# Windowed attention followed by a mixture of experts on 8 cores: projections cut into halves and spread over the attention steps, weights loaded in the order of heads, three first expert slices loaded later

## The chip, the cores and the metric

The kernel runs on 8 cores of one Trainium2 chip, one program on all of them, each with its own 2048 tokens. A core has a tensor engine (PE), a vector engine (DVE), a scalar engine (ACT), GpSimd (POOL) and a sync engine (SP), which work through their own instruction streams and wait for each other by semaphores. The metric is the device time of the slowest core in microseconds (us).

## The reference

```python
# x: (2, 8192, 1024), 16 heads of 64, windows of 128 tokens
qkv = x @ w_qkv                                  # projections q, k, v
k_ctx, v_ctx = ...                               # keys and values of windows n-1, n, n+1 (384 tokens)
scores = einsum('bhnqe,bhnke->bhnqk', q * 64**-0.5, k_ctx); scores = where(valid, scores, -1e9)
x = layernorm(x + softmax(scores) @ v_ctx)
gate = softmax(x @ Wg + bg); top 2 of 8 experts, their weights normalized to sum 1
h = gelu(x @ W1[e] + b1[e]); y = h @ W2[e] + b2[e]        # 1024 -> 4096 -> 1024
x = layernorm(x + sum over the two experts of weight * y)
```

## The kernel before

A core computes 2048 tokens, which are 16 windows of 128, and reads one more window on either side. It has three stages.

**Attention.** The tokens (with the borders) are nine chunks `c` of 256. A step `n` of 128 is one window `w = n // 8` and one pair of heads `p = n % 8`. For a step the tensor engine multiplies queries with keys (`scores(n)`, L502, and L507 for the mask in the first and the last window), the vector engine takes the maximum (`maxima(n)`, L748), the scalar engine exponentiates two heads (`exps(n)`, L647), the tensor engine transposes (`turn(n)`, L517), the scalar engine copies out (`move(n)`, L655), and the tensor engine multiplies with the values (`values(n)`, L532). After four steps the vector engine divides by the sums (`scale`, L756 and L760), GpSimd adds the residual (L356), the vector engine takes the moments (L768). After eight, GpSimd normalizes the window (L366), the result is transposed (item "x") and multiplied with the gate's weights (item "g").

The tensor engine runs its stream in the order in which it is written: in iteration `it` it does `scores(it + 2)`, then the items of `STEPS[it]`, then `turn(it + 1)`, then `values(it)`. The vector engine does `scale` (every fourth iteration, ahead of the maxima), `maxima(it + 2)`, the evictions of the items of `STEPS[it]`, and `moments` (every fourth). The items ("fills") are projections: ("k", c, j), ("q", c, j) and ("v", c, i, half), each a sum over eight pieces of the 1024 inputs, accumulated in one of two PSUM banks `ps_f` and moved to SBUF by the vector engine (L721, L727, L733). A "k" or "q" item makes 256 of the 1024 outputs of a chunk, as two runs of eight matmuls with 256 columns, and a "v" item makes 512 outputs of half a chunk, as eight matmuls with 512 columns. So a chunk has 4 + 4 + 4 items. `FIRST` is the list of items that stand ahead of `scores(0)`: all of k and v of chunks 0 and 1, and two of q, 18 in all. `STEPS` is made by `step_fill()`: one item in each of steps 0 to 11, two in each of steps 12 to 14, then from step 16 on 12 items in 16 steps, and x and g in steps of their own. No projection stands in steps 111 to 127.

**Routing.** Short operations that depend on each other, mostly on the vector engine, choose experts and sort tokens into 39 blocks of 128 (until `xid`, L879).

**Experts.** A block `b` and a slice `s` of its expert's weights (8 slices) are a unit; `UNITS` is the order: (0,0) (0,1) (1,0) (0,2) (1,1) (0,3) (2,0) (1,2) (0,4) (2,1) ... For each unit the tensor engine does `first_product` (L590) and `second_product` (L601) from `slot[s]`, one of eight 2 MB weight slots. After unit `n` GpSimd issues the load of slice `s` for block `b + 1` (L449, an indirect DMA whose rows are out of bounds, and so skipped, where the expert is the same).

GpSimd issues every load that converts float32 to bfloat16, all on one software queue: at the start the chunks of x, the q, k, v weights, the constants; within the steps further chunks and `first_expert(s)` (L349), the load of slice `s` for block 0. Slots 3, 4 and 5 hold the k, q and v weights in the attention, and slot 7 holds the keys, so that these four are loaded when their tenant is done: 3, 4 and 5 at step 112, and 7 after the last scores.

Of the kernel before, what the change touches and what calls it, by code (L numbers as in the profile page):

```python
# [33 lines left out]
def first_fill():  # L34

    out = []
    for j in range(4):
        out += [("k", 0, j, 0), ("k", 1, j, 0)]
    for half in range(2):
        out += [("v", c, i, half) for c in range(2) for i in range(2)]  # L40
    out += [("q", 0, 0, 0), ("q", 0, 1, 0)]
    return out


def chunk_fill(c):
    return ([("k", c, j, 0) for j in range(4)] + [("v", c, i, half) for i in range(2) for half in range(2)]
            + [("q", c, j, 0) for j in range(4)])


def step_fill():  # L50


    steps = [[] for _ in range(NP)]
# [4 lines left out]
    todo = [("q", 0, 2, 0), ("q", 0, 3, 0)] + [("q", 1, j, 0) for j in range(4)]  # L58
    todo += chunk_fill(2)[:4] + chunk_fill(2)[4:]
    at = 0  # L60
    for item in todo:
        while len(steps[at]) >= (1 if at < 12 else 2):
            at += 1
        steps[at].append(item)
        if at >= 12:
            at += 0
    for c in range(3, NCK):
        at = 16 * (c - 2)
        for item in chunk_fill(c):
            while steps[at]:  # L70
                at += 1
            steps[at].append(item)
# [41 lines left out]
def build_nc():  # L114
# [213 lines left out]
    def gpsimd_program(e):  # L328
# [13 lines left out]
        for half in range(2):  # L342
            e.dma_start(out=slot[5][:, 4096 * half:4096 * (half + 1)], in_=wvd[half]).then_inc(wv_in[half], 16)
        for j in range(4):
            e.dma_start(out=slot[4][:, 2048 * j:2048 * (j + 1)], in_=wqd[j]).then_inc(wq_in[j], 16)
            if j == 0:
                x_chunk(2)
# [21 lines left out]
        for it in range(NP):  # L369
# [67 lines left out]
        rows(1)  # L437
        e.wait_ge(wid_done, 1)
        nxt = 2
        for n, (b, s) in enumerate(UNITS):  # L440
# [3 lines left out]
            last_moves(n)  # L444
            if b + 1 < NBLK:
# [12 lines left out]
    def tensor_program(t):  # L458
        def fill(f):
# [710 lines left out]
```

## Time and profile before

| | |
|---|---|
| median of 3 runs | 1681.8 us (1680.6 to 1849.46) |
| the profiled execution | 1685.15 us, span of its slowest core 1683.6 us |
| spans of the cores | 1643.6 to 1683.6 us |
| mean granted clock of the tensor engine | 0.950 to 0.954 |
| busy: PE, DVE, ACT, POOL | 88%, 51%, 37%, 31% of the span |
| chain that ended last | PE 74%, DMA 12%, DVE 4%, issue 4%, ACT 4% |
| attention's first scores, last turn | 57.0 us, 388.6 us |
| first expert matmul | 426.5 us |

The profile is of one execution and one core, the slowest. Shares of busy time are means over three stages that have different limits, so a question about one stage has to be put to that stage. "Idle before" is the time in which an engine had nothing running ahead of an instruction, with what released it.

### The profile page before, as it was taken

How to read it: one execution, taken by the hardware profiler on the slowest of the kernel's cores; microseconds unless marked ns; L12 is line 12 of the kernel's file. 1: busy time of each engine (PE TensorE's matmuls, PEld its weight loads, DVE VectorE, ACT ScalarE, POOL GpSimd, SP SyncE). 2: the span in 40 equal slices, each digit the busy share in tenths (PEclk: the TensorE clock that was granted, in tenths of full speed). 3: DMA queues.
4: the chain of work that ended last, by engine and by line, in shares of the span. 5: the costliest groups of instructions: out<-in, count | busy, mean ns of one | idle time of the engine just before them, and what ended most of it. 6: DMA issues, size and time to landing. Idle time of an engine off the chain costs nothing.

```text
span 1683.6 us, 43719 instructions; the slowest of 8 cores (1643.6 to 1683.6 us)
## 1 busy us (share of the span) xinstructions
PE 1480.5 (88%) x16473; PEld 1083.9 (64%) x16473; DVE 856.9 (51%) x1498; ACT 630.3 (37%) x1939; POOL 518.7 (31%) x487
## 2 busy tenths in 40 slices
PE   4899899873799997997997999999999789999981
PEld 3676666652677775775775777777767566676650
DVE  1577777766344643343343344444445446456654
ACT  0467777772233332332332233333323223233331
POOL 2033333231232322232222223332344334444331
PEclk9999999975899999999999999999999889999995
DMA  9634532166106779779679777777978998822233
GB/s 168 118 67 110 110 91 52 39 122 117 33 14 133 162 148 185 154 157 185 142 151 175 148 150 151 145 144 142 162 175 199 183 220 174 190 86 81 86 127 112
DMA packets 70265, 223.41 MB, mean 133 GB/s; under 512 B 40176, under 2 KB 40688, under 8 KB 61616
## 3 DMA queue, kind: packets, MB, share of 16 engines
q0 software_dynamic: 59408, 187.37, 57.8%
q1 hardware_dynamic: 10656, 33.25, 5.5%
q8 instruction: 139, 2.28, 0.5%
q14 instruction: 62, 0.51, 0.1%
HBM read 1391.51 MB, written 33.03 MB: 846 GB/s over the span
## 4 chain that ended last, share of the span: by engine, by line
PE 74%; DMA 12%; DVE 4%; issue 4%; ACT 4%; POOL 1%; another core or an unknown queue 0%; DVEq 0%; ACTq 0%; POOLq 0%; SPq 0%
PE ps_h L590 31%; PE ps_y L601 30%; DMA w<-wf,wid 8%; PE ps_f L473 6%; DMA wA<-wq 3%; ACT probs L647 2%; PE ps_f L478 2%; PE ps_t L517 2%; DVE nmax L748 2%; ACT pT L655 1%; PE ps_s L502 1%; PE ps_x L578 1%; PE ps_av L532 1%; DVE hotr L872 0%
## 5 line engine op out<-in xcount | busy, mean ns | idle before, releaser
L687 ACT ACTIVATE hT<-ps_h,b1s 128x128 bf16<-128x128 f32 x1248 | 356.6, 368 | 806.6 <-PE ps_h L590 731.9
L933 DVE TENSOR_TENSOR y_acc<-ps_y,y_acc 128x512 f32<-128x512 f32 x546 | 372.9, 690 | 532.8 <-PE ps_y L601 508.7
L590 PE MATMUL ps_h<-xb,w 128*128 128x128 bf16 x6240 | 396.8, 223 | 66.3 <-DMA w<-wf,wid 54.5
L590 PEld LDWEIGHTS ps_h<-xb,w 128*128 128x128 bf16 x6240 | 376.0, 100 | 109.1 <-issue 75.3
L601 PE MATMUL ps_y<-w,hT 128*128 128x512 bf16 x1560 | 371.4, 381 | 4.2 <-issue 2.9
L449 POOL DMA_INDIRECT w<-wf,wid x190 | 189.7, 998 | 507.1 <-PE ps_y L601 356.1
L590 PEld LDWEIGHTS ps_h<-xb,wA 128*128 128x128 bf16 x3744 | 220.1, 98 | 31.4 <-issue 4.5
L601 PEld LDWEIGHTS ps_y<-w,hT 128*128 128x128 bf16 x1560 | 144.9, 98 | 145.6 <-issue 9.2
L590 PE MATMUL ps_h<-xb,wA 128*128 128x128 bf16 x3744 | 230.1, 220 | 2.7 <-issue 2.5
L601 PE MATMUL ps_y<-wA,hT 128*128 128x512 bf16 x936 | 226.0, 384 | 2.2 <-DVE y_acc L933 1.5
L449 POOL DMA_INDIRECT wA<-wf,wid x114 | 112.8, 990 | 264.6 <-PE ps_y L601 259.7
L647 ACT ACTIVATE probs<-ps_s,nmax 128x384 bf16<-128x384 f32 x256 | 146.4, 577 | 73.0 <-DVE nmax L748 71.5
L473 PE MATMUL ps_f<-xt_s,wA 128*128 128x256 bf16 (+1 forms) x1152 | 134.9, 273 | 19.8 <-DMA wA<-wk 17.8
L601 PEld LDWEIGHTS ps_y<-wA,hT 128*128 128x128 bf16 x936 | 87.6, 99 | 88.8 <-issue 8.4
L748 DVE TENSOR_REDUCE nmax<-ps_s 128x2 f32<-128x768 f32 x128 | 121.9, 953 | 28.2 <-PE ps_s L507 11.1
L473 PEld LDWEIGHTS ps_f<-xt_s,wA 128*128 128x128 bf16 x1152 | 105.4, 100 | 44.2 <-issue 31.8
L356 POOL TENSOR_TENSOR xpre<-xpre,attn 128x512 f32<-128x512 f32 x31 | 39.2, 1264 | 217.8 <-DVE attn L760 217.8
L655 ACT COPY pT<-ps_t 128x768 bf16<-128x768 bf16 x128 | 102.0, 797 | 4.8 <-PE ps_t L517 4.8
L517 PE MATMUL ps_t<-cb_s,probs 128*128 128x128 bf16 x768 | 67.9, 228 | 40.7 <-ACT pT L655 37.0
L933 DVE TENSOR_TENSOR y_acc<-ps_y,w 128x512 f32<-128x512 f32 x78 | 53.5, 691 | 93.7 <-PE ps_y L601 86.4
L517 PEld LDWEIGHTS ps_t<-cb_s,probs 128*128 128x128 bf16 x768 | 53.4, 101 | 57.1 <-issue 49.4
L478 PE MATMUL ps_f<-wA,xt_s 128*128 128x512 bf16 x288 | 67.0, 380 | 3.0 <-DMA wA<-wv 3.0
(160 smaller groups left out, 854.3 us busy)
## 6 DMA issues: line engine op xcount, KB each, us to landing
yrows<-y_acc SPq DMA_DIRECT2D x39, 512.0 KB
xpre<-xr SPq DMA_DIRECT2D x16, 512.0 KB, 4.4
w<-wf POOLq DMA_DIRECT2D x4, 2048.0 KB
wA<-wf POOLq DMA_DIRECT2D x3, 2048.0 KB
xt_s<-xT POOLq DMA_DIRECT2D x9, 512.0 KB, 5.5
x1rows<-x1b SPq DMA_DIRECT2D x16, 256.0 KB, 2.2
w<-wf,wid POOLq DMA_INDIRECT x190
w<-wf POOLq DMA_DIRECT2D x1, 2304.0 KB
```

The lines of the kernel that those rows point to most:

```text
L356: e.tensor_tensor(out=xpre[:, w % 3, 512 * half:512 * half + 512], in0=xpre[:, w % 3, 512 * half:512 * half + 512], in1=attn[:, hb % 2, :] ...
L449: e.indirect_dma_start(out=slot[s], out_offset=None, in_=wfd[s], in_offset=bass.IndirectOffsetOnAxis(ap=wid[:, b + 1:b + 2], axis=0), boun ...
L473: mm = t.matmul(bank[:, 256 * i:256 * i + c1 - c0], wt[:, a, dc, 128 * i:128 * i + 128], xt_s[:, c % 3, dc, c0:c1], start=(dc == 0), stop= ...
L478: mm = t.matmul(bank[:], xt_s[:, c % 3, dc, 128 * a:128 * a + 128], wv_s[:, half, dc, :], start=(dc == 0), stop=(dc == 7))
L517: mm = t.transpose(ps_t[:, 384 * a + 128 * j:384 * a + 128 * j + 128], probs[:, n % 3, a, 128 * j:128 * j + 128], I_b)
L590: mm = t.matmul(ps_h[n % 2][:, fc, :], slot[s][:, 512 * dc + 128 * fc:512 * dc + 128 * fc + 128], xb[:, b % RX, dc, :], start=(dc == 0), s ...
L601: mm = t.matmul(ps_y[:, 2 * (n % 2) + dh, :], hT[:, n % 3, fc, :], slot[s][:, 4096 + 1024 * fc + 512 * dh:4096 + 1024 * fc + 512 * dh + 51 ...
L647: s.activation(out=probs[:, n % 3, a, :], in_=ps_s[:, 2 * (n % 2) + a, 0:384], func=AF.Exp, bias=nmax[:, n % 4, a:a + 1], scale=1.0, accum ...
L655: s.copy(out=pT[:, n % 3].rearrange("p a k -> p (a k)"), in_=ps_t[:, 0:768]).then_inc(pt_kept, 1)
L687: a = s.activation(out=hT[:, n % 3, fc, :], in_=ps_h[n % 2][:, fc, :], func=AF.Gelu, bias=b1s[:, b % RB, 4 * sl + fc:4 * sl + fc + 1])
L748: v.reduce_max(out=nmax[:, n % 4, :], in_=ps_s[:, 2 * (n % 2):2 * (n % 2) + 2, 0:384], axis=AX.X, negate=True).then_inc(max_done, 1)
L933: v.tensor_tensor(out=acc, in0=ps_y[:, 2 * (n % 2) + dh, :], in1=acc if s else slot[0][:, SLW + 512 * dh:SLW + 512 * dh + 512], op=ALU.add ...
```

## The change

Projections are cut in halves. An item of k or q now makes 128 outputs (one pair of heads, `p` from 0 to 7) with eight matmuls of 256 columns, and an item of v 256 outputs of 128 tokens. A chunk has 8 + 8 + 8 items. Scores wait for the item of their own pair, and values for the quarter of v that they read.

`FIRST` keeps 18 items, now halves: for pairs 0 to 3 k of chunks 0 and 1 and q of chunk 0, and the first two quarters of v of three windows. `EARLY` puts the same for the other pairs and quarters into steps 0 to 3 (3, 3, 6 and 6 items). All later items have a due step, computed from the scores or values that read them, and `step_fill()` places them backwards from it: two a step below step 16, from there one in even steps and two in odd ones. The last projection stands in step 123. Items x and g come one step later.

The initial loads are in the order k0, x1, q0, v0, constants, k1, q1, k2, q2, v1, k3, q3, wg, x2 behind x0. Of the expert slices, slot 3 is loaded at step 116, slot 4 at step 123, slot 5 after the first two gathers `rows(0)` and `rows(1)`, and slot 7 ahead of the reload of unit 4.

```diff
-def first_fill():
-    for j in range(4):
-        out += [("k", 0, j, 0), ("k", 1, j, 0)]
-    for half in range(2):
-        out += [("v", c, i, half) for c in range(2) for i in range(2)]
-    out += [("q", 0, 0, 0), ("q", 0, 1, 0)]
+def first_pair(p):
+    return [("k", 0, p, 0), ("k", 1, p, 0), ("q", 0, p, 0)]
+def first_quarter(r):
+    return [("v", 0, r, 0), ("v", 0, r, 1), ("v", 1, r, 0)]
+FIRST = first_pair(0) + first_pair(1) + first_quarter(0) + first_quarter(1) + first_pair(2) + first_pair(3)
+EARLY = [first_pair(4), first_pair(5), first_quarter(2) + first_quarter(3), first_pair(6) + first_pair(7)]
+def due():
+    for c in range(1, NCK):
+        for p in range(8):
+            if c > 1:
+                out.append((16 * (c - 1) + p - 5, "k", c, p, 0))
+            out.append((16 * (c - 1) + 8 + p - 4, "q", c, p, 0))
+        for i in range(1 if c == 1 else 0, 2):
+            out += [(16 * (c - 1) + 8 * i + 2 * r - 3, "v", c, r, i) for r in range(4)]
 def step_fill():
+    for at, kind, c, p, i in reversed(due()):
+        while len(steps[at]) >= (2 if at < 16 else 1 + at % 2):
+            at -= 1
+        steps[at].insert(0, (kind, c, p, i))
-        for kind, at in (("x", 8 * w + 15), ("g", 8 * w + 17)):
+        for kind, at in (("x", 8 * w + 16), ("g", 8 * w + 18)):
...
-            if it == NP - 16:
-                e.wait_ge(fill_done, max(FILL_AT[f] for f in FILL if f[0] in "kvq") + 1)
-                for s in (3, 4, 5):
-                    first_expert(s)
-        e.wait_ge(sc_done, NP)
-        first_expert(7)
+            if it == NP - 12:
+                e.wait_ge(fill_done, max(FILL_AT[f] for f in FILL if f[0] == "k") + 1)
+                first_expert(3)
+            if it == NP - 5:
+                e.wait_ge(fill_done, max(FILL_AT[f] for f in FILL if f[0] == "q") + 1)
+                first_expert(4)
...
         rows(1)
+        e.wait_ge(fill_done, max(FILL_AT[f] for f in FILL if f[0] == "v") + 1)
+        first_expert(5)
...
             last_moves(n)
+            if n == 4:
+                e.wait_ge(sc_done, NP)
+                first_expert(7)
...
-                for i in range(2):
-                    for dc in range(8):
-                        mm = t.matmul(bank[:, 256 * i:256 * i + c1 - c0], wt[:, a, dc, 128 * i:128 * i + 128],
-                                      xt_s[:, c % 3, dc, c0:c1], start=(dc == 0), stop=(dc == 7))
+                for dc in range(8):
+                    mm = t.matmul(bank[:, 0:c1 - c0], wt[:, a // 2, dc, 128 * (a % 2):128 * (a % 2) + 128],
+                                  xt_s[:, c % 3, dc, c0:c1], start=(dc == 0), stop=(dc == 7))
...
-            t.wait_ge(fill_kept, max(FILL_AT["k", (w + 2) // 2, p // 2, 0], FILL_AT["q", c, p // 2, 0]) + 1)
+            t.wait_ge(fill_kept, max(FILL_AT["k", (w + 2) // 2, p, 0], FILL_AT["q", c, p, 0]) + 1)
```

The order of the instructions shows the change at three places. The first is the start of the tensor engine's stream; `ps_f<-xt_s,wA` are k and q items, `ps_f<-wA,xt_s` v items, `ps_s` scores, `ps_t` a turn. Before:

```order
L473 MATMUL ps_f<-xt_s,wA 128x256 x128
L478 MATMUL ps_f<-wA,xt_s 128x512 x64
L473 MATMUL ps_f<-xt_s,wA 128x128 x32
L502 MATMUL ps_s<-w,q_s 128x384 x2
L507 MATMUL ps_s<-mask_s,onek 128x384 x2
```

And of the change, up to the same scores:

```order
L490 MATMUL ps_f<-xt_s,wA 128x256 x16
L490 MATMUL ps_f<-xt_s,wA 128x128 x8
L490 MATMUL ps_f<-xt_s,wA 128x256 x16
L490 MATMUL ps_f<-xt_s,wA 128x128 x8
L495 MATMUL ps_f<-wA,xt_s 128x256 x48
L490 MATMUL ps_f<-xt_s,wA 128x256 x16
L490 MATMUL ps_f<-xt_s,wA 128x128 x8
L490 MATMUL ps_f<-xt_s,wA 128x256 x16
L490 MATMUL ps_f<-xt_s,wA 128x128 x8
L521 MATMUL ps_s<-w,q_s 128x384 x2
L526 MATMUL ps_s<-mask_s,onek 128x384 x2
```

The work ahead of the first scores went from 17 to 8 units of a full item (16 matmuls of 256 columns). The second place is the vector engine in two iterations of the attention, the first with a `scale` at its head (`nmax` is the maximum, `q_s` and `v_s` are evictions, BN_STATS the moments). Before, iterations 28 and 29:

```order
L756 RECIPROCAL lrcp<-lsum 128x8
L760 TENSOR_TENSOR attn<-ps_av,lrcp 128x512
L748 TENSOR_REDUCE nmax<-ps_s 128x2
L727 TENSOR_SCALAR q_s<-ps_f 128x512
L748 TENSOR_REDUCE nmax<-ps_s 128x2
L727 TENSOR_SCALAR q_s<-ps_f 128x512
L768 BN_STATS bst<-xpre 128x6
```

And of the change, iterations 20 and 21:

```order
L774 RECIPROCAL lrcp<-lsum 128x8
L778 TENSOR_TENSOR attn<-ps_av,lrcp 128x512
L766 TENSOR_REDUCE nmax<-ps_s 128x2
L745 TENSOR_SCALAR q_s<-ps_f 128x256
L766 TENSOR_REDUCE nmax<-ps_s 128x2
L750 CAST v_s<-ps_f 128x256
L745 TENSOR_SCALAR q_s<-ps_f 128x256
L786 BN_STATS bst<-xpre 128x6
```

Each iteration had one eviction of 512 columns, and has one or two of 256. The third place is GpSimd's stream from the last steps of the attention to the first expert reloads (`xg` is a gather for `rows`, `wA` slots 3 to 5, `w` the other slots). Before:

```order
L349 DMA wA<-wf 128x8192 x3
L356 TENSOR_TENSOR xpre<-xpre,attn 128x512
L366 TENSOR_SCALAR x1b<-xpre,mv 128x1024
L356 TENSOR_TENSOR xpre<-xpre,attn 128x512 x2
L366 TENSOR_SCALAR x1b<-xpre,mv 128x1024
L349 DMA w<-wf 128x8192
L391 DMA xg<-x1rows,xid 128x1024 x4
L449 DMA w<-wf,wid 128x9216
```

And of the change:

```order
L404 DMA xg<-x1rows,xid 128x1024 x2
L362 DMA wA<-wf 128x8192
L404 DMA xg<-x1rows,xid 128x1024 x2
L467 DMA w<-wf,wid 128x9216
L467 DMA w<-wf,wid 128x8192
L467 DMA w<-wf,wid 128x9216
L467 DMA w<-wf,wid 128x8192
L404 DMA xg<-x1rows,xid 128x1024
L362 DMA w<-wf 128x8192
L467 DMA w<-wf,wid 128x8192
```

Two loads of 2 MB have moved behind the first gathers, one ahead of the first reload and one ahead of the fifth.

## Rows read from the trace of the kernel before

**Rows 1.** Busy time by window: PE, PEld, DVE, ACT, POOL, granted clock, DMA, GB/s.
```profile
180.00:220.00 40.00, 36.42 (x412) 27.27 (x411) 30.30 (x46) 30.82 (x84) 13.69 (x8) 1.00 0.50 107
...
366.00:389.00 23.00, 15.21 (x158) 9.75 (x157) 11.34 (x17) 16.84 (x45) 8.43 (x5) 0.65 1.01 166
```

**Rows 2.** Timeline of PE's start: start us, us, instruction, idle before, releaser.
```profile
15.27 3.57 PE L473 MATMUL ps_f<-xt_s,wA 128*128 128x256 bf16 x16 [15.27 <-DMA wA<-wk]
...
19.42 2.62 PE L473 MATMUL ps_f<-xt_s,wA 128*128 128x256 bf16 x16 [0.58 <-DMA xt_s<-xT]
...
24.56 12.18 PE L473 MATMUL ps_f<-xt_s,wA 128*128 128x256 bf16 x96 [2.51 <-DMA wA<-wk]
...
39.77 13.97 PE L478 MATMUL ps_f<-wA,xt_s 128*128 128x512 bf16 x64 [3.04 <-DMA wA<-wv]
...
56.03 1.05 PE L473 MATMUL ps_f<-xt_s,wA 128*128 128x128 bf16 x16 [1.39 <-DMA wA<-wq]
```

**Rows 3.** Timeline of PE: turn(0), turn(4) and turn(127) of the attention.
```profile
61.34 0.49 PE L517 MATMUL ps_t<-cb_s,probs 128*128 128x128 bf16 x6 [3.50 <-ACT probs L647]
...
72.17 0.50 PE L517 MATMUL ps_t<-cb_s,probs 128*128 128x128 bf16 x6
...
388.55 0.80 PE L517 MATMUL ps_t<-cb_s,probs 128*128 128x128 bf16 x6 [1.46 <-ACT pT L655]
```

**Rows 4.** Timeline of PE: one step with a full projection.
```profile
162.63 1.90 PE L478 MATMUL ps_f<-wA,xt_s 128*128 128x512 bf16 x8
...
164.37 0.50 PE L517 MATMUL ps_t<-cb_s,probs 128*128 128x128 bf16 x6
...
165.25 1.90 PE L478 MATMUL ps_f<-wA,xt_s 128*128 128x512 bf16 x8
```

**Rows 5.** Timeline of three engines: steps with a small projection, turn(108) to turn(111).
```profile
340.64 0.50 PE L517 MATMUL ps_t<-cb_s,probs 128*128 128x128 bf16 x6
...
341.86 0.69 DVE L760 TENSOR_TENSOR attn<-ps_av,lrcp 128x512 f32<-128x512 f32 x1 [0.17 <-DVE lrcp L756]
...
342.47 0.95 DVE L748 TENSOR_REDUCE nmax<-ps_s 128x2 f32<-128x768 f32 x1
...
343.15 0.49 PE L517 MATMUL ps_t<-cb_s,probs 128*128 128x128 bf16 x6 [0.57 <-ACT pT L655]
343.33 0.41 DVE L727 TENSOR_SCALAR q_s<-ps_f 128x256 bf16<-128x256 f32 x1
...
343.56 0.58 ACT L647 ACTIVATE probs<-ps_s,nmax 128x384 bf16<-128x384 f32 x1 [0.56 <-DVE nmax L748]
...
345.38 0.59 ACT L647 ACTIVATE probs<-ps_s,nmax 128x384 bf16<-128x384 f32 x1
...
345.63 0.50 PE L517 MATMUL ps_t<-cb_s,probs 128*128 128x128 bf16 x6 [0.52 <-ACT pT L655]
...
347.46 0.50 PE L517 MATMUL ps_t<-cb_s,probs 128*128 128x128 bf16 x6
```

**Rows 6.** Groups by form, 108 to 331 us: busy us, mean ns, idle before.
```profile
L721 DVE CAST w<-ps_f 128x512 bf16<-128x512 f32 x24 | 16.6, 692 | 12.5 <-PE ps_f L473 11.8
```

**Rows 7.** Timeline of POOL, then of PE, at the first expert units.
```profile
421.49 1.03 POOL L391 DMA_INDIRECT xg<-x1rows,xid  x1 [0.27 <-issue]
...
436.25 0.99 POOL L449 DMA_INDIRECT w<-wf,wid  x1 [7.59 <-DVE y_acc L933]
...
453.25 0.99 POOL L449 DMA_INDIRECT w<-wf,wid  x1 [2.13 <-PE ps_y L601]
454.51 1.00 POOL L391 DMA_INDIRECT xg<-x1rows,xid  x1 [0.27 <-issue]
456.91 0.99 POOL L449 DMA_INDIRECT w<-wf,wid  x1 [1.40 <-PE ps_y L601]
...
438.73 3.57 PE L590 MATMUL ps_h<-xb,w 128*128 128x128 bf16 x32 [4.05 <-DMA w<-wf,wid]
...
466.82 1.95 PE L590 MATMUL ps_h<-xb,w 128*128 128x128 bf16 x32
```

More of the change, by code:

```diff
@@ L31 @@
 RY, RX, RB = 6, 6, 8
-def first_fill():
-    out = []
-    for j in range(4):
-        out += [("k", 0, j, 0), ("k", 1, j, 0)]
-    for half in range(2):
-        out += [("v", c, i, half) for c in range(2) for i in range(2)]
-    out += [("q", 0, 0, 0), ("q", 0, 1, 0)]
[L42 to L47, printed above, removed]
-def step_fill():
-    steps = [[] for _ in range(NP)]
+def first_pair(p):
+    return [("k", 0, p, 0), ("k", 1, p, 0), ("q", 0, p, 0)]
@@ new lines, in first_quarter @@
+def first_quarter(r):
[3 more added lines that the diff above has]
+def due():
+    out = []
+    for c in range(1, NCK):
[5 more added lines that the diff above has]
+            out += [(16 * (c - 1) + 8 * i + 2 * r - 3, "v", c, r, i) for r in range(4)]
+    return sorted(out)
@@ L54, in step_fill @@
+def step_fill():
+    steps = [list(row) for row in EARLY] + [[] for _ in range(NP - len(EARLY))]
+    for at, kind, c, p, i in reversed(due()):
+        while len(steps[at]) >= (2 if at < 16 else 1 + at % 2):
+            at -= 1
+        assert at >= len(EARLY)
+        steps[at].insert(0, (kind, c, p, i))
     for w in range(NW):
-        for kind, at in (("x", 8 * w + 15), ("g", 8 * w + 17)):
+        for kind, at in (("x", 8 * w + 16), ("g", 8 * w + 18)):
             if at < NP:
                 steps[at].append((kind, w, 0, 0))
-    todo = [("q", 0, 2, 0), ("q", 0, 3, 0)] + [("q", 1, j, 0) for j in range(4)]
@@ L59, in step_fill @@
[L59 to L72, printed above, removed]
     return steps
-FIRST = first_fill()
 STEPS = step_fill()
-LAST = [(kind, w, 0, 0) for w in range(NW) for kind, at in (("x", 8 * w + 15), ("g", 8 * w + 17)) if at >= NP]
+LAST = [(kind, w, 0, 0) for w in range(NW) for kind, at in (("x", 8 * w + 16), ("g", 8 * w + 18)) if at >= NP]
@@ L332, in x_chunk, with k_weights, q_weights, v_weights @@
             e.dma_start(out=xt_s[:, c % 3].rearrange("p c t -> p (c t)"), in_=xTd[c]).then_inc(xt_in[c % 3], 16)
+        def k_weights(j):
+            e.dma_start(out=slot[3][:, 2048 * j:2048 * (j + 1)], in_=wkd[j]).then_inc(wk_in[j], 16)
+        def q_weights(j):
+            e.dma_start(out=slot[4][:, 2048 * j:2048 * (j + 1)], in_=wqd[j]).then_inc(wq_in[j], 16)
+        def v_weights(half):
+            e.dma_start(out=slot[5][:, 4096 * half:4096 * (half + 1)], in_=wvd[half]).then_inc(wv_in[half], 16)
         x_chunk(0)
-        e.dma_start(out=slot[3][:, 0:2048], in_=wkd[0]).then_inc(wk_in[0], 16)
+        k_weights(0)
         x_chunk(1)
-        for j in range(1, 4):
-            e.dma_start(out=slot[3][:, 2048 * j:2048 * (j + 1)], in_=wkd[j]).then_inc(wk_in[j], 16)
+        q_weights(0)
+        v_weights(0)
         e.dma_start(out=cb[:], in_=cbd).then_inc(cb_in, 16)
         e.dma_start(out=mask_s[:].rearrange("p a k -> p (a k)"), in_=maskd).then_inc(mask_in, 16)
-        e.dma_start(out=wg_s[:].rearrange("p c e -> p (c e)"), in_=wgd).then_inc(wg_in, 16)
[L342 to L347, printed above, removed]
+        k_weights(1)
+        q_weights(1)
+        k_weights(2)
+        q_weights(2)
+        v_weights(1)
+        k_weights(3)
+        q_weights(3)
+        e.dma_start(out=wg_s[:].rearrange("p c e -> p (c e)"), in_=wgd).then_inc(wg_in, 16)
+        x_chunk(2)
         def first_expert(s):
@@ L523, in values @@
             t.wait_ge(pt_kept, n + 1)
-            if n % 4 == 0:
-                if n:
-                    t.wait_ge(nrm_done, n // 4)
-                t.wait_ge(fill_kept, FILL_AT["v", (w + 2) // 2, (w + 2) % 2, p // 4] + 1)
+            if n % 4 == 0 and n:
+                t.wait_ge(nrm_done, n // 4)
+            if n % 2 == 0:
+                t.wait_ge(fill_kept, FILL_AT["v", (w + 2) // 2, p // 2, (w + 2) % 2] + 1)
             for a in range(2):
@@ L720, in fill @@
                     v.wait_ge(sc_done, 16 * c - 32)
-                v.tensor_copy(out=k_s[:, 2 * a:2 * a + 2, 256 * (c % 3):256 * (c % 3) + 256],
-                              in_=bank.ap().rearrange("p (i t) -> p i t", i=2)).then_inc(fill_kept, 1)
+                v.tensor_copy(out=k_s[:, a, 256 * (c % 3):256 * (c % 3) + 256], in_=bank[:, 0:256]
+                              ).then_inc(fill_kept, 1)
             elif kind == "q":
@@ L732, in fill @@
                     v.wait_ge(av_done, 16 * c - 32)
-                v.tensor_copy(out=v_s[:, c % 3, a, 512 * half:512 * half + 512], in_=bank[:]).then_inc(fill_kept, 1)
+                v.tensor_copy(out=v_s[:, c % 3, half, 256 * a:256 * a + 256], in_=bank[:, 0:256]
+                              ).then_inc(fill_kept, 1)
             elif kind == "x":
```

14 lines of the change are left out of this document (7 added, 7 removed).

## The prediction

> **What bounds the kernel now.** I read the busy time by window first, since the change touches the attention and the first expert units only. In the middle of the attention PE is busy 36.42 of 40 us at full clock, DVE 30.30, ACT 30.82 [rows 1]. The reader is to see that PE leads there and that two engines stand close behind. In the last stretch PE is busy 15.21 of 23 us at a granted clock of 0.65 (it has no projections left), and still a step is not shorter.
>
> The timeline of PE gives a step with a full projection: projection to projection 165.25 - 162.63 = 2.62 us, of which the projection is 164.37 - 162.63 = 1.74 and all the rest (turn, values, scores) 0.88 [rows 4]. PE doesn't wait in it: it is the bound.
>
> Steps with a small projection show what binds when PE has less to do. The last q items have 16 matmuls of 128 columns, half of the work of a full item, so PE has 0.88 + 0.87 = 1.75 us of work. Yet turn(109) and turn(110) wait for ACT, and the four turns stand at 340.64, 343.15, 345.63, 347.46 [rows 5]. Odd and even steps form two loops that run through PE, DVE and ACT: turn(n), values, scores, maximum, exponentials, copy, turn(n + 2). The free one takes 347.46 - 343.15 = 4.31 us for two steps. The other, in which `scale` stands ahead of the maximum on DVE (the division at 341.86, so that the maximum starts only at 342.47), takes 345.63 - 340.64 = 4.99.
>
> At the start PE waits for loads: k weights until 15.27 and 24.56, v until 39.77, q until 56.03, and turn(0) comes at 61.34 [rows 2, 3]. PE's work there is small against that; the load queue is the bound.
>
> **The start.** The loads land in the order of issue, and their pace can be read off: from 24.56 to 39.77 came two k slices (0.5 MB each), the constants (0.3) and half of v (1.0), so 2.3 MB in 15.2 us, 6.6 us a MB; from 39.77 to 56.03 came 2.5 MB at 6.5 [rows 2]. In the new order q0 takes the place of k1 at 24.5, and then v0 lands at 31.1, the constants at 33, k1 36.4, q1 39.7, k2 43.0, q2 46.3, v1 52.9, k3 56.2, q3 59.5. Ahead of the scores PE has six v halves from 31.1 on: two of them at the low clock (16 matmuls of 256 columns took 3.57 us after an idle stretch [rows 2]), four at 0.87, to 38.2. Pair 2 then needs q1, and with pair 3 ends at 42.6. From the last projection to turn(0) it was 61.34 - 57.08 = 4.3 us [rows 2, 3], so turn(0) comes at 46.9 instead of 61.3.
>
> Much of that lead is given back, since steps 0 to 3 now hold 18 halves. Step 0: 3.6 + 0.45 at the low clock; step 1: 2.2; step 2: 6 x 0.87 = 5.2, its weights there at 52.9; step 3: 4.4, its weights there at 59.5. With about 1.2 us of other work in each (the mask adds to 0.88), and 1 us to the first of them, turn(4) comes at 67.5 instead of 72.17 [rows 3]: **4.7 us gained**.
>
> **The steps.** The matmuls stay the same in sum, but what is left of them is laid evenly: 176 halves in steps 4 to 123. PE needs 0.88 + 0.87 = 1.75 in an even step and 0.88 + 1.74 = 2.62 in an odd one, 4.37 for two, against a loop of 4.31, or 4.99 where `scale` is in it. `scale` falls into every second pass of the even loop. The shortest round of four steps is 4.99 (even loop) + 1.75 + 2.62 (PE) = 9.36 us, and in every second of them x and g add 0.3 to PE's part: 9.5, so 2.38 a step. Two evictions in a step with moments or the two small ACT operations of a window may push it a little; I take 2.39. A lower end is 4.99 + 4.31 = 9.30, which is 2.33 a step, and the upper end is 2.48, halfway to the 2.62 of rows 4, if slips of the two loops add up.
>
> Before, turn(4) to turn(127) took 388.55 - 72.17 = 316.4 us for 123 steps, 2.57 each [rows 3]. After, 123 x 2.39 = 294.0, and 1.7 for the masks of the first and the last window: 295.7. **20.7 us gained**, 28 at the lower end and 10 at the upper. The low clock of the last steps goes too, since projections now stand there; that is in the sum.
>
> Twice as many evictions cost DVE 24 x 0.41 - 12 x 0.69 = 1.6 us in 16 steps [rows 5, 6], 0.10 a step. DVE had 30.30 / 40 x 2.57 = 1.95 us of work a step, and gets 2.05, less than 2.39, so I cost it at nothing; if it isn't hidden it is 12 us, a rival below. The Trainium skill (VectorE: DVE Perf Modes, The TRN2 errata) says that an instruction of the vector engine pays a fixed part whatever its size, and advises operands of 512 elements or more, which speaks against halves. The trace agrees with the fixed part: half of the columns take 0.41 of 0.69 us. By rule and row alike the price is the 0.10 us a step above; whether it is paid depends on the loop.
>
> **The tail of the attention.** The last window's x item now stands behind x and g of the window before, whose copies on DVE come after the last moments: one more copy of 0.69 us in DVE's chain less what it hides, **0.6 us lost**. Slots 3 and 4 load during the last 12 steps, 2 MB at 166 GB/s [rows 1] or 12.6 us each, and are done before the gathers. GpSimd's wait at step 123 is for a projection that PE does before the values that the next residual needs; it costs nothing. Routing is a serial chain, unchanged.
>
> **The expert units.** Slots 5 and 7 now load behind the gathers, on the queue of the reloads. Slot 5 is issued right behind the gather of 421.49, lands about 13 us later, at 436, and two gathers follow. The reload for unit 2 was issued at 436.25 and PE waited 4.05 us for it, until 438.73 [rows 7]. It would land near 441: **2 us lost**. The load of slot 7 is issued behind the gather of 454.51 and lands near 469. Behind it is the reload of 456.91, for unit 9, whose matmuls started at 466.82 without a wait [rows 7]: it lands near 470.3, **3.5 us lost**. The bounds are 0 and two full loads, 25 us. Unit 12 (slot 5) and unit 21 (slot 7) come long after their loads. The Trainium skill (DMA: Bandwidth & Descriptors, Queues, rings and completion order) says that within a ring descriptors are consumed in the order in which they came. Rows 2 agree, since weights land in the order of issue; the 5.5 us rest on rows alone.
>
> **Sum.** -4.7 - 20.7 + 0.6 + 5.5 = -19.3 us against the profiled execution's 1685.15 (span 1683.6 and 1.5 around it), so 1665.9; it is 3.3 above the median of 1681.8, and for the median I predict **1662.5**.
>
> **Rivals.** (1) The loops run at their floor and the late loads are hidden: 2.33 a step gives 28 us, nothing is lost to the loads: -4.7 - 28 + 0.6 = -32, 1650 in the median. For it: the loop of rows 5. Against it: PE's own 4.37 and the queue.
> (2) The smaller evictions are paid in the loop, as the rule of the VectorE page would have it: a half that ends late stands ahead of the next maximum on DVE. At 0.10 us a step that is 12 us back: 1675. For it: DVE would be 86% busy in a step. Against it: in rows 5 the eviction at 343.33 is over before the scores that the next maximum needs.
> (3) Slower: both late loads are exposed in full. Each is 12.6 us, and after such a wait PE runs at the low clock (a first product took 3.57 us at 438.73, and 1.95 at 466.82 [rows 7]), 1.6 each: 28.4 us lost where the rest gains 24.8, so 1685. It decides when over 24.8 us are exposed. For it: the next reload sits right behind each load. Against it: the first has most of its time before PE asks for the reload, the second 11 us.
> (4) The evening out does nothing, because a step with two halves costs 2.62 and one with one half is held at 2.48 as in rows 5: a step of 2.55 gains 2.5 us; with the start and the losses, 1681.
>
> **How the numbers follow.** The forecast (1655 to 1670) 0.62, rival (1) 0.14, (2) 0.12, (3) 0.07, (4) 0.05. The range 1648 to 1678 takes in (1) and (2) and leaves out (3), (4) and the far edge of (1). 2% is 33.6 us, about what a measurement of this kernel can tell from no change. Faster by over that needs 1648 or less: 0.12, from the edge of (1). Slower by over 2% needs 34 us lost on top of all gains: 0.03.
>
> **What would show it.** turn(0) near 47 and turn(4) near 67.5; steps in the middle that alternate and average 2.39, with PE over 90% busy; a granted clock of 1.00 until step 123; turn(127) near 363; a wait of some 6 us ahead of unit 2 and one of 3 to 4 us ahead of unit 9, for a reload. A mean step of 2.5 or more, or PE waiting for evictions, would make the prediction wrong.

## The result, and the profile after

The changed kernel takes 0.9953 of the time of the kernel before (95% interval 0.9931 to 0.9975), which is 7.9 us less than 1687.7 us, the median of the kernel before beside it. The prediction had 19.3 us less. The profiled execution took 1674.62 us, with a span of 1673.1 (before 1683.6); the slowest core is core 1 in both, so stages can be set side by side.

Busy time by window, after: the middle of the attention, and a stretch in its last steps (columns as in [rows 1]).

```profile
180.00:220.00 40.00, 37.80 (x456) 30.64 (x454) 32.25 (x60) 30.83 (x84) 13.65 (x8) 1.00 0.48 108
350.00:372.00 22.00, 17.72 (x246) 12.80 (x244) 15.86 (x30) 18.27 (x52) 10.27 (x7) 1.00 0.78 154
```

PE went from 36.42 to 37.80 us of 40, and the clock stays at 1.00 to the end, where [rows 1] had 0.65. So the work was laid evenly, as it was meant. Now PE's start, and turn(0), turn(4) and turn(127), against [rows 2, 3]:

```profile
15.09 1.87 PE L490 MATMUL ps_f<-xt_s,wA 128*128 128x256 bf16 x8 [15.09 <-DMA wA<-wk]
...
24.66 5.28 PE L490 MATMUL ps_f<-xt_s,wA 128*128 128x128 bf16 x32 [2.77 <-DMA wA<-wq]
31.16 5.92 PE L495 MATMUL ps_f<-wA,xt_s 128*128 128x256 bf16 x48 [1.23 <-DMA wA<-wv]
...
39.31 3.19 PE L490 MATMUL ps_f<-xt_s,wA 128*128 128x128 bf16 x32 [0.30 <-DMA wA<-wq]
...
46.75 0.50 PE L536 MATMUL ps_t<-cb_s,probs 128*128 128x128 bf16 x6 [3.50 <-ACT probs L665]
...
67.70 0.50 PE L536 MATMUL ps_t<-cb_s,probs 128*128 128x128 bf16 x6
...
372.78 0.49 PE L536 MATMUL ps_t<-cb_s,probs 128*128 128x128 bf16 x6 [1.15 <-ACT pT L673]
```

The start came as forecast: v0 at 31.16, turn(0) at 46.75, turn(4) at 67.70 instead of 72.17. Between turn(4) and turn(127) lie 305.1 us, 2.48 a step, where the prediction had 295.7. Most of the miss is there.

The steps go in rounds of four. From turn(32) on they take 2.21, 3.01, 1.96 and 3.10 us (10.28) where x and g stand, and 2.13, 2.87, 1.82 and 2.63 (9.45) where they don't. The prediction had 9.66 and 9.36. The timeline of PE and DVE shows a round with x and g, from its first even step:

```profile
138.51 0.20 DVE L774 RECIPROCAL lrcp<-lsum 128x8 f32<-128x8 f32 x1
138.54 1.05 PE L490 MATMUL ps_f<-xt_s,wA 128*128 128x256 bf16 x8
138.89 0.69 DVE L778 TENSOR_TENSOR attn<-ps_av,lrcp 128x512 f32<-128x512 f32 x1 [0.17 <-DVE lrcp L774]
139.43 0.61 PE L501 MATMUL ps_f<-cb_s,x1b 128*128 128x128 bf16 x8
139.50 0.95 DVE L766 TENSOR_REDUCE nmax<-ps_s 128x2 f32<-128x768 f32 x1
...
140.36 0.41 DVE L739 CAST w<-ps_f 128x256 bf16<-128x256 f32 x1
140.48 0.34 PE L521 MATMUL ps_s<-w,q_s 64*128 64x256 bf16 x4
...
141.13 1.03 PE L490 MATMUL ps_f<-xt_s,wA 128*128 128x256 bf16 x8 [0.31 <-DVE w L739]
...
144.55 0.96 DVE L766 TENSOR_REDUCE nmax<-ps_s 128x2 f32<-128x768 f32 x1
...
145.43 0.41 DVE L739 CAST w<-ps_f 128x256 bf16<-128x256 f32 x1
...
145.76 0.16 DVE L760 TENSOR_TENSOR Lg<-ps_f,bg_s 128x8 f32<-128x8 f32 x1
...
146.20 1.03 PE L495 MATMUL ps_f<-wA,xt_s 128*128 128x256 bf16 x8 [0.41 <-DVE Lg L760]
```

The even step's half ends on PE near 139.4. Its eviction stands on DVE behind `scale` and the maximum, and starts at 140.36. Meanwhile x has taken the other of the two banks, so the first half of the odd step (the eight matmuls of one half item) needs the bank of this eviction: PE is ready at 140.82 and starts at 141.13, 0.36 us after the eviction's end at 140.77. The same comes five us later with g, behind the moments (the profile names Lg, the last to be evicted; by the kernel's count PE waits for the eviction of 145.43, which ends at 145.84, again 0.36 ahead of 146.20). PE's waits from 180 to 332 us on core 1, after (us in total, times, longest):

```profile
PE ps_f L490 <- DVE Lg L760: 1.8, 4, 0.6
PE ps_t L536 <- ACT pT L673: 1.8, 8, 0.3
PE ps_f L495 <- DVE Lg L760: 1.7, 4, 0.4
PE ps_f L495 <- DVE q_s L745: 1.3, 4, 0.3
PE ps_f L490 <- DVE w L739: 1.3, 4, 0.3
```

and the same view of the kernel before, whose only entry is the loop of [rows 5]:

```profile
PE ps_t L517 <- ACT pT L655: 13.1, 15, 1.2
```

So one wait went (13.1 to 1.8) and another came: 6.1 us in 152 for the return of a bank.

Then the expert units. POOL, and PE, after (against [rows 7]):

```profile
406.98 0.61 POOL L362 DMA_DIRECT2D wA<-wf  x1
...
420.90 0.99 POOL L467 DMA_INDIRECT w<-wf,wid  x1 [7.60 <-DVE y_acc L951]
...
441.55 0.61 POOL L362 DMA_DIRECT2D w<-wf  x1
443.02 1.03 POOL L467 DMA_INDIRECT w<-wf,wid  x1 [0.86 <-PE ps_y L619]
```

```profile
411.09 6.15 PE L608 MATMUL ps_h<-xb,w 128*128 128x128 bf16 x64
...
424.17 3.57 PE L608 MATMUL ps_h<-xb,w 128*128 128x128 bf16 x32 [4.86 <-DMA w<-wf,wid]
...
434.87 1.95 PE L608 MATMUL ps_h<-xb,w 128*128 128x128 bf16 x32 [0.36 <-DMA w<-wf,wid]
...
457.24 3.49 PE L608 MATMUL ps_h<-xb,w 128*128 128x128 bf16 x32 [4.20 <-DMA w<-wf,wid]
460.57 1.89 PE L619 MATMUL ps_y<-wA,hT 128*128 128x512 bf16 x8
```

From the first expert matmul to the second product behind unit 9's first one, which I call the expert stretch: 411.09 to 460.57, 49.48 us. Before it was 426.45 to 468.61, 42.16. The sum of the stages on core 1: -4.5 for the start, -11.3 for the steps, +0.4 from turn(127) to the first expert matmul, +7.3 for the expert stretch, together -8.1 us of the 10.5 between the two spans. The predicted terms were -4.7, -20.7, +0.6 and +5.5.

### The profile page after: what moved, and what is told of

It reads as the page before. It is cut to its first block, busy times and chain, and to the rows that moved or that the text cites. A ratio compares the mean times of both kernels' runs of the same rounds, so it can differ in the third digit from the quotient of the medians.

```text
span 1673.1 us, 44956 instructions; the slowest of 8 cores (1636.7 to 1673.1 us)
## 1 busy us (share of the span) xinstructions
PE 1481.9 (89%) x16761; PEld 1102.9 (66%) x16761; DVE 869.3 (52%) x1606; ACT 625.2 (37%) x1939; POOL 518.6 (31%) x487
## 4 chain that ended last, share of the span: by engine, by line
PE 74%; DMA 12%; issue 4%; ACT 4%; DVE 3%; DVEq 1%; POOL 0%; another core or an unknown queue 0%; ACTq 0%; POOLq 0%; SPq 0%
PE ps_h L608 31%; PE ps_y L619 30%; DMA w<-wf,wid 9%; PE ps_f L490 5%; PE ps_f L495 3%; ACT probs L665 2%; PE ps_t L536 2%; DMA wA<-wq 2%; ACT pT L673 1%; PE ps_s L521 1%; DVE nmax L766 1%; PE ps_x L596 1%; PE ps_av L551 1%; DVEq L788 1%; PE ps_f L501 0%
## 5 line engine op out<-in xcount | busy, mean ns | idle before, releaser
L490 PE MATMUL ps_f<-xt_s,wA 128*128 128x256 bf16 (+1 forms) x1152 | 147.2, 274 | 26.6 <-DMA wA<-wk 15.1
L619 PEld LDWEIGHTS ps_y<-wA,hT 128*128 128x128 bf16 x936 | 88.8, 100 | 91.4 <-issue 13.1
L766 DVE TENSOR_REDUCE nmax<-ps_s 128x2 f32<-128x768 f32 x128 | 122.0, 953 | 19.3 <-PE ps_s L521 6.3
L495 PE MATMUL ps_f<-wA,xt_s 128*128 128x256 bf16 x576 | 73.8, 272 | 8.2 <-DVE Lg L760 2.9
L536 PE MATMUL ps_t<-cb_s,probs 128*128 128x128 bf16 x768 | 63.6, 218 | 12.9 <-ACT pT L673 9.1
L495 PEld LDWEIGHTS ps_f<-wA,xt_s 128*128 128x128 bf16 x576 | 53.5, 97 | 21.3 <-issue 15.1
```

Of the source, the lines that this page charges most:

```text
L490: mm = t.matmul(bank[:, 0:c1 - c0], wt[:, a // 2, dc, 128 * (a % 2):128 * (a % 2) + 128], xt_s[:, c % 3, dc, c0:c1], start=(dc == 0), stop ...
L495: mm = t.matmul(bank[:, 0:256], xt_s[:, c % 3, dc, 128 * half:128 * half + 128], wv_s[:, a // 2, dc, 256 * (a % 2):256 * (a % 2) + 256], s ...
L536: mm = t.transpose(ps_t[:, 384 * a + 128 * j:384 * a + 128 * j + 128], probs[:, n % 3, a, 128 * j:128 * j + 128], I_b)
L619: mm = t.matmul(ps_y[:, 2 * (n % 2) + dh, :], hT[:, n % 3, fc, :], slot[s][:, 4096 + 1024 * fc + 512 * dh:4096 + 1024 * fc + 512 * dh + 51 ...
L766: v.reduce_max(out=nmax[:, n % 4, :], in_=ps_s[:, 2 * (n % 2):2 * (n % 2) + 2, 0:384], axis=AX.X, negate=True).then_inc(max_done, 1)
```

## The experiments

Two theories for the steps. **Late bank**: PE waits for a bank because an eviction stands behind other work on DVE; it depends on where three items meet in an odd or even step. **Paid evictions**: DVE's 0.10 us a step, for twice as many evictions, is paid in the loop whatever the order. Step times are of core 1. Where no edit is said to reach the late loads, they stand as in the changed kernel.

**Two halves in even steps.**

```diff
-        while len(steps[at]) >= (2 if at < 16 else 1 + at % 2):
+        while len(steps[at]) >= (2 if at < 16 else 2 - at % 2):
```

> The changed kernel, from step 16 on with two halves in even steps and one in odd ones (the changed kernel has it the other way round); x and g stay in even steps. The number of matmuls and of evictions is the same. Theory A: a step of the changed kernel takes 2.47 us and not 2.39 because the two PSUM banks of the projections come back late: in an even step DVE evicts the half only behind the scale or the moments and a maximum, and PE, with two halves in the next step, waits for the bank 0.3 to 0.5 us in each step behind an x or a g. With two halves in the even steps the bank of the first is asked for again only a step later, so that these waits fall in the six of eight steps without x and g; where an x or g makes three items in an even step a wait of up to 0.9 us comes for it. Mean step 2.38 to 2.45. Theory B: the greater number of evictions costs DVE the same wherever they stand; mean step 2.47 as in the changed kernel.

Ratio 1.0014 (0.995 to 1.0077), mean step 2.54. Neither forecast. x and g now are a third item, and the wait is longer and sits right ahead of them (core 1):

```profile
140.46 0.61 PE L501 MATMUL ps_f<-cb_s,x1b 128*128 128x128 bf16 x8 [0.56 <-DVE w L739]
...
145.99 0.34 PE L507 MATMUL ps_f<-wg_s,x1T 128*128 128x8 bf16 x8 [0.52 <-DVE w L739]
```

A round with them takes 3.80, 1.77, 3.55 and 1.76 (10.88), one without 2.64, 2.36, 2.64 and 1.76 (9.40). PE's waits for a bank rise from 6.1 to 9.0 us in the window of 152. The same number of evictions, another order, another time: paid evictions can't say this, late bank does. The expectation had named this wait, but its mean step of 2.38 to 2.45 left too little for it.

**Two halves in even steps, x and g in odd ones, behind one half.**

```diff
-        while len(steps[at]) >= (2 if at < 16 else 1 + at % 2):
+        while len(steps[at]) >= (2 if at < 16 else 2 - at % 2):
-        for kind, at in (("x", 8 * w + 16), ("g", 8 * w + 18)):
+        for kind, at in (("x", 8 * w + 17), ("g", 8 * w + 19)):
```

> As e8 (two halves in even steps, one in odd ones), and x and g moved by one step into odd ones, where they are the second item and not the third. All counts of instructions stay. Theory A (late banks): no item asks for a bank whose eviction still stands behind a scale or moments and a maximum, so PE doesn't wait for evictions; a round of four steps is 9.4 us without x and g and about 9.6 with them, mean step 2.38 where the changed kernel has 2.47 and e8 has 2.54; turn(127) 10 to 12 us earlier than in the changed kernel. Theory B (the number of evictions is paid): 2.47 or more.

Ratio 0.9971 (0.9926 to 1.0017). No step holds three items any more. PE's waits, 180 to 332 us, are down to one entry (core 1):

```profile
PE ps_t L536 <- ACT pT L673: 5.7, 16, 0.4
```

Rounds with x and g take 2.63, 2.37, 2.63, 2.32 (9.95, the others up to 10.2), those without 2.63, 2.37, 2.63, 1.76 (9.39). The mean is 2.44 from turn(16) to turn(112) against 2.48, and turn(16) to turn(127) take 270.6 us, 3.8 less. (From turn(4) on it is 5.5 less, but 1.7 of that lie ahead of the first step that the edit touches: there the changed kernel has a stall of the kind that the last section describes.) All cores agree: their mean step from turn(16) to turn(112) is 2.47 to 2.51 in the changed kernel, 2.54 on every core with two halves in even steps alone, and 2.43 to 2.46 here. So late bank accounts for some 4 of the 9.4 us that the steps missed by; I had expected 10 to 12. The loop of turn and copy now holds PE instead. For the whole kernel no gain is shown, as the interval takes in the changed kernel's 0.9953: turn(127) came 3.5 us earlier, but the expert stretch took 52.45 us here, with waits of 6.53 and 6.07.

**Only x and g moved**, the halves as in the changed kernel, so that an odd step holds two halves and x or g.

```diff
-        for kind, at in (("x", 8 * w + 16), ("g", 8 * w + 18)):
+        for kind, at in (("x", 8 * w + 17), ("g", 8 * w + 19)):
```

> The changed kernel with x and g moved by one step into the odd ones, where they stand behind two halves; the halves stay where they are. Theory A: the second half of an odd step now asks for a bank about when its eviction is over, and the wait is at most that of x for the bank of the first half, 0.4 us; a round with x and g is 9.8 to 9.9 us (10.27 in the changed kernel), mean step 2.41. Theory B: 2.47.

Ratio 1.011 (1.0083 to 1.0136), mean step 2.49: missed. Waits for a bank are gone too (0.3 us), yet a round with x and g takes 1.82, 3.39, 1.77, 3.35, which is 10.3 as in the changed kernel. The loops set it now:

```profile
PE ps_t L536 <- ACT pT L673: 3.6, 9, 0.4
PE ps_f L507 <- issue: 1.1, 7, 0.2
PE ps_f L501 <- DVE w L739: 0.3, 1, 0.3
```

So the bank wait is one way to pay for a third item, and an odd step of 3.4 us another, which the short even step beside it doesn't win back; of the orders tried only the one before, with two items in a step at most, saves some of it. The ratio is worse than these steps explain: turn(127) came 4 us later than in the changed kernel, 2.4 of them ahead of turn(4), and the expert stretch took 51.21 us; the rest is open.

**Evictions of 128 columns**, twice as many again, on top of the order without waits. The cut shows those of v; k and q are done alike.

```diff
+                for u in range(2):
+                    o = v.tensor_copy(out=v_s[:, c % 3, half, 256 * a + 128 * u:256 * a + 128 * u + 128],
+                                      in_=bank[:, 128 * u:128 * u + 128])
+                o.then_inc(fill_kept, 1)
```

> e9 (two halves in even steps, x and g in odd ones, no wait for banks) with every eviction of a k, q or v item made by two instructions of 128 columns and not one of 256: 48 in 16 steps, where the changed kernel has 24 and the kernel before 12. This measures the disputed cost of the number of evictions by itself. An eviction takes 0.42 us for 256 columns and 0.69 for 512, so about 0.28 for 128: 0.14 us more for each of 1.5 halves, 0.2 us more of DVE's time in a step, 2.2 of 2.42 us. Theory A (the number is hidden as long as no bank is asked for that stands behind it): mean step 2.42 to 2.50. Theory B (DVE's time is paid): 2.62 or more.

There is no ratio for this kernel, so it is judged by its trace. Groups by form, 180 to 332 us, of this kernel (core 6, its slowest), then of the changed one (core 1; busy us, mean ns):

```profile
L748 DVE TENSOR_SCALAR q_s<-ps_f 128x128 bf16<-128x128 f32 x64 | 15.5, 284 | 1.2 <-PE ps_f L507 0.6
```

```profile
L745 DVE TENSOR_SCALAR q_s<-ps_f 128x256 bf16<-128x256 f32 x32 | 13.5, 422 | 9.7 <-PE ps_f L490 9.7
```

128, 256 and 512 columns take 284, 422 and 692 ns [rows 6], so a single eviction costs some 0.15 us whatever its size. The Trainium skill (VectorE: DVE Perf Modes, The TRN2 errata) has a fixed part for instructions that read PSUM, as these do, and advises 512 elements or more against the one of reads from SBUF; the trace agrees with a fixed part. But two evictions in a row overlap: 64 of 284 ns are busy for 15.5 us only, 0.24 each. So DVE's busy time in the window rose from 124.2 us in the kernel with half as many evictions to 128.6, 0.07 us a step, where the expectation had 0.2: the test was a third as strong as meant. The mean step on core 1 is 2.447 against 2.441. Six cores of this kernel lie at 2.444 to 2.447 and five of the other at 2.427 to 2.428, so 0.02 of the 0.07 may be paid. For the 0.10 us a step of the change that would be some 3 us in all (my estimate from these numbers), not 12: paid evictions falls as the account of the miss, and a small part of it isn't ruled out.

**`scale` behind the maximum**, to free the even loop of it.

```diff
-            if it % 4 == 0 and it:
-                scale(it // 4 - 1)
             if it + 2 < NP:
                 maxima(it + 2)
+            if it % 4 == 0 and it:
+                scale(it // 4 - 1)
```

> The changed kernel, with the scale behind the maximum on DVE in every fourth step, not ahead of it. The prediction took the loop with the scale in it (4.99 us for two steps, against 4.31) for what holds the even steps. Theory A: the maximum comes 0.7 us earlier, but the sums of four steps leave their PSUM bank 1 us later, and the next values wait for that on PE, in its order ahead of the next scores and of two halves: a round of four steps is 0.3 to 0.5 us longer, mean step 2.52 to 2.60. Rival: the loop is what counts, mean step 2.35.

Ratio 1.0056 (1.0022 to 1.009), mean step 2.65. The wait moves to the values, which need the accumulator bank that the division reads (core 1):

```profile
PE ps_av L551 <- DVE attn L778: 9.9, 15, 1.0
PE ps_f L495 <- DVE Lg L760: 1.6, 4, 0.4
```

9.9 us in 152 are some 0.17 a step, and 2.48 became 2.65. `scale` stands in the loop whichever side of the maximum it is on.

**All 36 early halves ahead of the first scores**, which undoes the early start alone.

```diff
-FIRST = first_pair(0) + first_pair(1) + first_quarter(0) + first_quarter(1) + first_pair(2) + first_pair(3)
-EARLY = [first_pair(4), first_pair(5), first_quarter(2) + first_quarter(3), first_pair(6) + first_pair(7)]
+FIRST = first_pair(0) + ... + first_pair(4) + first_pair(5) + first_quarter(2) + first_quarter(3) + first_pair(6) + first_pair(7)
+EARLY = [[], [], [], []]
```

> The changed kernel, with the 18 halves of steps 0 to 3 put back ahead of the first scores (36 items ahead of them, none in steps 0 to 3); the order of the loads stays. Theory: the last q weights land at 59.5 us, so turn(0) is near 66 instead of 46.8, and the four steps without projections take 2.2 to 2.6 each, so turn(4) is at 75 to 76 instead of 67.7: 7 to 8 us longer. So the early first scores are worth about that, and the rest of their lead of 14.6 us is given back to the projections in steps 0 to 3. Rival: the start is bound by the loads whatever the order, turn(4) within 2 us of the changed kernel.

Ratio 0.9997 (0.9933 to 1.0061). turn(0) at 69.4 and turn(4) at 79.4, which is 11.7 later than in the changed kernel; the steps behind go as there. I had expected 75 to 76 for turn(4). So spreading the early halves is worth more than the 4.5 us to the kernel before: without it the new order of loads and halves would be later than the old one at 72.17.

**The kernel before, with the two late loads alone.**

```diff
-                for s in (3, 4, 5):
+                for s in (3, 4):
                     first_expert(s)
-        e.wait_ge(sc_done, NP)
-        first_expert(7)
...
         rows(1)
+        first_expert(5)
...
+            if n == 4:
+                e.wait_ge(sc_done, NP)
+                first_expert(7)
```

> The kernel before, with this one part of the change: slot 5 loaded behind the first two gathers, slot 7 ahead of the reload of unit 4. Theory: the attention is as before (turn(127) near 388.6 us), the waits ahead of units 2 and 9 are 4.9 and about 4.2 us, and the whole is 6 to 8 us longer than before. Rival: no difference over 2 us, if the kernel before has other slack there.

Ratio 1.0062 (0.9985 to 1.014). Its expert stretch takes 46.05 us, 3.9 more than in the kernel before; the waits are 4.50 for unit 2 and, where the kernel before has none, 3.08 for unit 9. Expected were 6 to 8. By the trace the loads cost something by themselves, less than in the changed kernel; the ratio's interval takes in 1, so the whole time doesn't show it.

**The changed kernel with both loads ahead of the gathers.**

```diff
+        e.wait_ge(fill_done, max(FILL_AT[f] for f in FILL if f[0] == "v") + 1)
+        first_expert(5)
+        e.wait_ge(sc_done, NP)
+        first_expert(7)
         def rows(b):
...
         rows(1)
-        e.wait_ge(fill_done, ...)
-        first_expert(5)
...
-            if n == 4:
-                e.wait_ge(sc_done, NP)
-                first_expert(7)
```

> The changed kernel, with the loads of slots 5 and 7 put back ahead of the gathers: slot 5 after the last v item, slot 7 after the last scores. Theory: in the changed kernel each of these two 2 MB loads stands on the queue ahead of a reload that PE then waits for (4.86 us ahead of unit 2, 4.20 us ahead of unit 9, where before had 4.05 and none), and a low clock follows. With the loads early, the wait ahead of unit 2 is 4.0 to 4.1 us and that ahead of unit 9 is gone; from the first expert matmul to the second product of unit 8 (the one behind the first product of unit 9) it takes 42.2 us as before and not 49.5, so about 7 us off the whole, 1668 to 1672 where the changed kernel has 1676 to 1679. Rival: the lead of the early stage is lost elsewhere in the expert stage whatever the loads do; then the whole stays within 2 us of the changed kernel.

Ratio 0.9908 (0.985 to 0.9967). It is lower than the changed kernel's 0.9953 (0.9931 to 0.9975), but the two intervals overlap, so the trace has to decide. PE, at the first expert matmul and at unit 2, core 1:

```profile
414.45 6.17 PE L608 MATMUL ps_h<-xb,w 128*128 128x128 bf16 x64
...
426.74 3.38 PE L608 MATMUL ps_h<-xb,w 128*128 128x128 bf16 x32 [4.07 <-DMA w<-wf,wid]
```

4.07 us is what the kernel before waits there (4.05, [rows 7]), the wait at unit 9 is gone, and the stretch is 41.25 us. So the whole loss of this stage is the late loads: 8.2 us by this pair. The Trainium skill (DMA: Bandwidth & Descriptors, Queues, rings and completion order) says of the hardware queues that each DMA engine consumes descriptors in ring order. These loads are on the software queue; the traces agree for it too, since the reload for unit 9 is late only in the kernels in which a 2 MB load stands ahead of it. In return the first expert matmul came 39.8 us behind turn(127) instead of 38.3.

**Slot 5 ahead of the gathers, slot 7 right behind the first two.**

```diff
+        e.wait_ge(fill_done, max(FILL_AT[f] for f in FILL if f[0] == "v") + 1)
+        first_expert(5)
         def rows(b):
...
         rows(1)
-        e.wait_ge(fill_done, ...)
-        first_expert(5)
+        e.wait_ge(sc_done, NP)
+        first_expert(7)
```

> The changed kernel, with slot 5 loaded ahead of the gathers (after the last v item) and slot 7 right behind the first two gathers. In e2 both stood ahead of them, and the gathers came 1.5 us late behind slot 7. Theory: here the gathers are as in the changed kernel (38.3 us from turn(127) to the first expert matmul, 39.8 in e2), the wait ahead of unit 2 is 4.9 us as in the changed kernel and that ahead of unit 9 is gone: from the first expert matmul to the second product behind unit 9's first it takes 42 to 43 us where the changed kernel takes 49.5. 6 to 7 us less than the changed kernel in the whole. Rival: slot 7 just moves the wait to another unit, and the stretch stays above 46 us.

Ratio 0.9922 (0.9899 to 0.9944). The stretch is 42.93 us, as expected: 4.91 at unit 2, no wait at unit 9. The first expert matmul came 40.0 us behind turn(127) all the same; I had expected 38.3, and PE's wait for the first gather was 6.58 us:

```profile
413.28 1.01 PE L596 MATMUL ps_x<-cb_s,xg 128*128 128x128 bf16 x8 [6.58 <-DMA xg<-x1rows,xid]
```

The lost time lies at different places in the two kernels. Here the gather is issued 32.2 us behind turn(127) (31.8 in the changed kernel), and PE uses it 5.0 us later instead of 3.7; with both loads ahead it is issued 33.6 us behind, and used 3.5 later. Why is open.

**The order without waits, with the loads of the last experiment**: slot 5 ahead of the gathers, slot 7 right behind the first two. Its edit is those two edits together.

> e9 and e12 together. Theory: the two gains add, since one is in the attention and the other in the first expert units: 10 to 12 us and 6 to 7 us less than the changed kernel, so 16 to 19; a ratio of 0.984 to 0.987 to the kernel before. Rival: the expert stage takes back what the attention gains, ratio above 0.99.

Ratio 0.9898 (0.9877 to 0.992), the lowest of all and faster than both kernels: 17 us under the kernel before. (The intervals of the two kernels with early loads overlap with it, so that it beats them isn't shown.) turn(127) came at 369.03 (3.7 earlier than in the changed kernel) and the stretch took 42.30. The expectation of 0.984 to 0.987 was too good, mostly because it counted on 10 to 12 us in the attention, where the same order had given 3.5 by itself. Of a second cause, stalls that the last section describes, 1.1 us show: between turn(9) and turn(10) lie 4.31 us, where the kernel with the same steps but late loads took 3.17.

**Not tried: more banks.** A third bank would let the eviction come late without a wait. Two halves fit into one bank, but PE would then write one half of a bank while DVE reads the other, which the Trainium skill (PSUM — Partial Sum Buffer, PSUM bank collisions raise a hardware error) names an error. No run here shows it, and what a third bank would give is open.

## Why the prediction was wrong

**The start: right.** -4.5 against -4.7. q0, v0 and turn(0) came within 0.2 us of the forecast, and q1 was there 0.4 us earlier; behind that PE waited for no load of these, so the later landings weren't tested.

**The steps: the failed term.** The prediction said "The shortest round of four steps is 4.99 (even loop) + 1.75 + 2.62 (PE) = 9.36 us, and in every second of them x and g add 0.3 to PE's part". The rounds without x and g came at 9.45, close: the two passes of the even loop took 5.00 and 4.45 us, forecast 4.99 and 4.37. Those with them came at 10.28, not 9.66. The working counted PE's busy time and DVE's, and not when a bank comes back: "less than 2.39, so I cost it at nothing" asks only whether DVE has time enough over a step. It had (32.25 of 40 us busy), but it is in order, and the eviction that PE wanted stood behind `scale` and a maximum. The rounds with x and g are where the sum went wrong: 14 rounds by some 0.6 are 8.4 us. 14 others by 0.09 are 1.3, a stall in the round behind turn(8) 2.5 and one behind turn(43) 1.2, 13.4 together. The mean of 2.39 had 1.5 us of allowance, and the 1.7 for masks didn't show (the round behind turn(4) took 9.31). That leaves 10.2, against a measured miss of 9.4. (The 176 halves of the prediction are 180 by the lists of the kernel; its sum goes by rounds and doesn't use them.)

By cause, the miss divides otherwise. The order without waits gets some 4 us back, and this is the late bank, shown by experiment. The two stalls are 3.7, and the prediction had no such term. The rest, under 2 us, isn't settled: the loop of turn and copy and the small part of the evictions that may be paid are both candidates. The step came out at 2.48, which the prediction had named as its upper end, "if slips of the two loops add up"; what it named there wasn't what happened.

**Rival (2)** gave the steps 12 us back by the size of the evictions. The time came nearer to it (1675) than to the forecast, but not by its mechanism: doubling the evictions again cost some 0.02 us a step. That its number was near is luck. What it said beside, "a half that ends late stands ahead of the next maximum on DVE", is the mirror of what happened: the maximum stood ahead of the half. **Rival (1)** and **rival (4)** fall, with 2.48 a step against 2.33 and 2.55. **Rival (3)**, 28 us lost to the loads, falls too: 7.3.

**The tail of the attention: right**, +0.4 against +0.6.

**The loads: right in mechanism, mis-sized.** "2 us lost" at unit 2 was 0.8 (a wait of 4.86 instead of 4.05): its reload is issued 9.8 us after the first expert matmul in both kernels (420.90 - 411.09, and 436.25 - 426.45 before), and slot 5 was issued early enough to be nearly out of its way. "3.5 us lost" at unit 9 was 5.7: a wait of 4.20, and then a first product of 3.49 us instead of 1.95, at a granted clock of 0.50 (1.00 at the product of 434.87). That 1.5 us stood in rival (3) and was left out of the sum. With 0.8 of smaller pieces (one of them a wait of 0.36) this is the 7.3 that was measured.

The rest, 2 us from the expert stretch to the end, was not looked into.

## What to carry over

When PE's work is laid so evenly that it is the bound, ask of each item not only what it costs on every engine but when its buffer comes back: find what stands ahead of its release on an engine that works in order, and count the buffers. An item that comes only now and then (here x and g) breaks a pattern that is in balance, so work it into a step that has room. A load that is moved to spare one stage should be followed down its queue to the first transfer that somebody waits for, with the low clock after that wait in its price (here a first product of 3.49 us instead of 1.95).

## What was not expected of the hardware

PE stalls for which the profile shows no releaser. In the changed kernel, between turn(9) and turn(10):

```profile
82.76 1.03 PE L495 MATMUL ps_f<-wA,xt_s 128*128 128x256 bf16 x8 [2.04 <-issue]
```

There are 3.9 us of them from 60 to 365 us. The same step took 4.86 us in this execution, and 3.17 to 5.13 on the other cores of it; 4.58 and 4.31 in two others whose steps are the same up to there, and 3.18 with both loads ahead of the gathers. So the order of the steps doesn't fix their size. The kernel before shows none on core 1.

The DMA records of the traces point to a cause. They hold 16 KB packets on a queue that the profile calls "instruction". One of them moved from 80.34 to 81.26, and PE went on at 82.76, 1.5 us behind its end; the stall that ends at 166.58 has one that ended at 165.07. On core 2, which has no stall there, the packet had ended at 78.32. From 60 to 345 us, all nine stalls of over 1.25 us on the eight cores of the changed kernel end 1.1 to 1.5 us behind the end of such a packet, and the kernel before has no stall of that length. That looks like PE waiting for its own instructions. No run moved these packets, so it isn't shown, and why the kernel before is spared is open.

An eviction's end and the start of the matmul that waited for it lie 0.36 us apart, both times above, and twice more at 181.88 and 201.60. With two banks in turn this gap is a part of each of these returns: at 141.13 the eviction had ended 0.05 us before PE was ready, and PE still waited 0.31.
